# A fused layernorm, attention and gated feed-forward block: reworked staging, with weight loads issued in batches as TensorE advances

## What was changed

- Opening: the scales' row becomes 128 rows, cleared by GpSimd, loaded after the biases; the matmul that spreads it follows 3 warm-up matmuls instead of 9, and 9 more follow it instead of 7. The 3 before block 0 are gone. Biases are split by GpSimd instead of ScalarE, and their two matmuls come before block 0.
- x is transposed, copied and split in halves of the contraction dimension, not by tile of rows; block 0's matmuls can start with the first half.
- The weights are scaled and split in another order, and attention sits elsewhere in VectorE's order.
- End: the last two downs of tile 1 go in two column halves into other PSUM banks, and what `ps_y` holds of tile 1 by then is added ahead of time.
- Loads: SyncE waits for `g_done`, `u_done`, `qkv_done` or `y_done` before most of the weights.

```diff
...
-WARM_UP, WARM_UP_MORE, WARM_UP_LAST = 9, 7, 3
+WARM_UP, WARM_UP_MORE = 3, 9
...
-    SCALE_AT = {4: [6, 7], 5: [8, 9]} | {n: [n + 4] for n in range(6, NBLK - 4)}
-    SPLIT_AT = {4: [6], 5: [7, 8]} | {n: [n + 3] for n in range(6, NBLK - 3)}
-    DN_AT = {4: [2, 3], 5: [4, 5]} | {n: [n] for n in range(6, NBLK - 2)} | {NBLK - 2: [NBLK - 2, NBLK - 1]}
+    SCALE_AT = {4: [7], 5: [8, 9], 6: [10], 7: [11], 9: [12], 10: [13]}
+    SPLIT_AT = {n: [n + 2] for n in range(4, NBLK - 2)}
+    DN_AT = {4: [2, 3]} | {n: [n - 1] for n in range(5, NBLK - 3)} | {NBLK - 3: [NBLK - 4, NBLK - 3], NBLK - 2: [NBLK - 2, LAST]}
...
-        scale_row = sb("scale_row", [1, NBLK * SCALES])
+        scale_row = sb("scale_row", [P, NBLK * SCALES])
...
+        KB_HALVES = (slice(0, KB // 2), slice(KB // 2, KB))
+        x_turned = [b.rearrange("p (kb t) -> p kb t", t=T) for b in (ps_y[:, 0], ps_u[:, 1])]
...
+        OUT_PIECES = [(0, slice(0, E), ps_y[:, 0]), (1, slice(0, E // 2), ps_kv[:, 0, 0:E // 2]),
+                      (1, slice(E // 2, E), ps_scale[:, 0:E // 2])]
...
-            for n in range(1, 4):
+            load_gate_up(1)
+            sp.wait_ge(xn_dve_done, 1)
+            load_gate_up(2)
+            sp.wait_ge(g_done, 1)
+            load_gate_up(3)
+            sp.dma_start(wkv[:], wkv_all).then_inc(wkv_in, 16)
+            sp.wait_ge(u_done, 1)
+            sp.dma_start(wq_raw[:], wq).then_inc(wq_in, 16)
+            load_gate_up(4)
+            sp.wait_ge(g_done, 3)
+            load_down(0)
+            load_down(1)
+            sp.wait_ge(g_done, 4)
+            load_gate_up(5)
+            load_gate_up(6)
+            load_down(2)
+            sp.wait_ge(qkv_done, 1)
+            load_down(3)
+            load_gate_up(7)
+            sp.wait_ge(g_done, 5)
+            load_gate_up(8)
+            sp.wait_ge(y_done, 1)
+            load_down(4)
+            load_gate_up(9)
+            for n in range(10, NBLK):
+                sp.wait_ge(y_done, n - 7)
+                load_down(n - 5)
                 load_gate_up(n)
-            sp.dma_start(wkv[:], wkv_all).then_inc(wkv_in, 16)
-            sp.dma_start(wq_raw[:], wq).then_inc(wq_in, 16)
-            for n in range(4, NBLK):
-                load_gate_up(n)
-                load_down(n - 4)
-            for n in range(NBLK - 4, NBLK):
+            for n in range(NBLK - 5, NBLK):
+                sp.wait_ge(y_done, n - 2)
                 load_down(n)
-            for i, (t, cols) in enumerate(OUT_PIECES):
+            for i, (t, cols, _) in enumerate(OUT_PIECES):
                 sp.wait_ge(acc_done, i + 1)
                 sp.dma_start(out_tiles[t][:, cols], acc[:, t, cols]).then_inc(stored, 16)
...
-            def transpose_tile(t):
-                for kb in range(KB):
-                    last = pe.transpose(ps_y[:, t, kb * P:(kb + 1) * P], xn[:, t, kb * P:(kb + 1) * P], ident[:])
+            def transpose_half(half):
+                for t in (1, 0):
+                    if t:
+                        pe.wait_ge(xn_dve_done, 1)
+                    else:
+                        pe.wait_ge(xn_act_done, 1)
+                    for i in range(KB // 2):
+                        kb = KB_HALVES[half].start + i
+                        last = pe.transpose(x_turned[half][:, i, t * P:(t + 1) * P], xn[:, t, kb * P:(kb + 1) * P], ident[:])
                 last.then_inc(t_done, 1)
 
             def spread_scales():
                 pe.wait_ge(scales_in, 16)
                 pe.wait_ge(ones_set, 1)
-                pe.matmul(ps_scale[:, 0:NBLK * SCALES], ones[0:1, :], scale_row[:], start=True, stop=True
+                pe.matmul(ps_scale[:, 0:NBLK * SCALES], ones[:], scale_row[:], start=True, stop=True
                           ).then_inc(scale_spread, 1)
 
+            def keys_values_queries_of(t):
+                return ps_y[:, t, 0:QKV] if t else ps_kv[:].rearrange("p t n -> p (t n)")[:, 0:QKV]
+            def spread_biases():
+                pe.wait_ge(bias_lo_done, 1)
+                for t in range(TILES):
+                    pe.matmul(keys_values_queries_of(t), ones_r[:], bias_parts[:], start=True, stop=False)
             def keys_values_queries(t):
                 cols = slice(t * P, (t + 1) * P)
-                to = ps_y[:, t, 0:QKV] if t else ps_kv[:].rearrange("p t n -> p (t n)")[:, 0:QKV]
-                pe.wait_ge(bias_lo_done, 1)
-                pe.matmul(to, ones_r[:], bias_parts[:], start=True, stop=False)
+                to = keys_values_queries_of(t)
...
             def first_gate_up():
 
-                pe.wait_ge(xhi_act_done, 1)
-                pe.wait_ge(xhi_dve_done, 1)
-                for p, (w, xt) in enumerate(((gu_hi, xT_hi), (gu_hi, xT_lo), (gu_lo, xT_hi))):
-                    for m, ps_m, done in ((GATE, ps_g, g_done), (UP, ps_u, u_done)):
-                        if p == 0:
-                            pe.wait_ge(gu_hi_done, gu_count(0, m))
-                        if p == 1 and m == GATE:
-                            pe.wait_ge(xlo_done, TILES)
-                        if p == 2:
-                            pe.wait_ge(gu_lo_done, gu_count(0, m))
-                        for kb in range(KB):
-                            last = pe.matmul(ps_m[:, 0, 0:T], w[:, 0, m, kb * P:(kb + 1) * P], xt[:, kb, :],
-                                             start=(p == 0 and kb == 0), stop=(p == 2 and kb == KB - 1))
-                        if p == 2:
-                            last.then_inc(done, 1)
+                for w, xt, m, first, final in ((gu_hi, xT_hi, GATE, True, False), (gu_hi, xT_hi, UP, True, False),
+                                               (gu_lo, xT_hi, GATE, False, False), (gu_hi, xT_lo, GATE, False, True),
+                                               (gu_hi, xT_lo, UP, False, False), (gu_lo, xT_hi, UP, False, True)):
+                    ps_m, done = (ps_g, g_done) if m == GATE else (ps_u, u_done)
+                    if first:
+                        pe.wait_ge(gu_hi_done, gu_count(0, m))
+                    if w is gu_lo:
+                        pe.wait_ge(gu_lo_done, gu_count(0, m))
+                    if xt is xT_lo and m == GATE:
+                        pe.wait_ge(xlo_done, 2)
+                    for kb in range(KB):
+                        if first and m == GATE and kb == 0:
+                            pe.wait_ge(xhi_dve_done, 1)
+                        if first and m == GATE and kb == KB // 2:
+                            pe.wait_ge(xhi_act_done, 1)
+                        last = pe.matmul(ps_m[:, 0, 0:T], w[:, 0, m, kb * P:(kb + 1) * P], xt[:, kb, :],
+                                         start=first and kb == 0, stop=final and kb == KB - 1)
+                    if final:
+                        last.then_inc(done, 1)
...
-            def down_tile(n, t, first=False, final=False):
+            def down_tile(n, t, to, cols=slice(0, E), first=False, final=False):
                 for i, (h, w) in enumerate(down_parts(n)):
-                    last = pe.matmul(ps_y[:, t, :], h[:, t * P:(t + 1) * P], w, start=first and i == 0,
+                    last = pe.matmul(to, h[:, t * P:(t + 1) * P], w[:, cols], start=first and i == 0,
                                      stop=final and i == 2)
                 return last
 
...
                     pe.wait_ge(kv_moved, 1)
                 wait_down(n)
                 for t in range(TILES):
-                    last = down_tile(n, t, first=n == 0)
+                    last = down_tile(n, t, ps_y[:, t], first=n == 0, final=n == LAST - 2 and t == 1)
                 last.then_inc(y_done, 1)
 
             def last_downs():
 
                 wait_down(LAST - 1)
-                down_tile(LAST - 1, 0)
-                wait_down(LAST)
-                down_tile(LAST, 0, final=True).then_inc(tile_done, 1)
-                down_tile(LAST - 1, 1)
-                down_tile(LAST, 1, final=True).then_inc(tile_done, 1)
+                pe.wait_ge(att_ops, VALUES_READ)
+                pe.wait_ge(gu_scaled, gu_count(LAST, UP))
+                for t, cols, to in OUT_PIECES:
+                    down_tile(LAST - 1, t, to, cols, first=t == 1)
+                    if t == 0:
+                        wait_down(LAST)
+                    down_tile(LAST, t, to, cols, final=True).then_inc(tile_done, 1)
 
             pe.wait_ge(warm_up_set, 1)
             warm(WARM_UP)
             spread_scales()
             warm(WARM_UP_MORE)
             pe.wait_ge(ident_set, 1)
-            pe.wait_ge(xn_dve_done, 1)
-            transpose_tile(1)
-            pe.wait_ge(xn_act_done, 1)
-            transpose_tile(0)
-            warm(WARM_UP_LAST)
+            for half in range(2):
+                transpose_half(half)
+            spread_biases()
...
+            act.dma_start(scale_row[0:1, :], scales).then_inc(scales_in, 16)
             act.wait_ge(eps_set, 1)
             nc.scalar.activation(warm[:, 0:1], eps[:], ACT.Sqrt, bias=eps[:])
-            bias_hi()
...
```

(99 more changed lines are left out.)

## The program it belongs to

```python
def layernorm(x): return (x - mean(x)) / sqrt(var(x) + 1e-5)
xn = layernorm(x)                                   # x [2, 1024, 512]
q = einsum('bse,edh->bsdh', xn, Wq) + bq            # Wq [512, 16, 32]
k = einsum('bse,edh->bsdh', xn, Wk) + bk            # Wk, Wv [512, 16, 8], each head used 4 times
v = einsum('bse,edh->bsdh', xn, Wv) + bv
attn = softmax(einsum('bsdh,bseh->bsde', q, k) / sqrt(16))   # within one row: 16 x 16
o = einsum('bsde,bseh->bsdh', attn, v)
g, u = xn @ (w1 * s1).T, xn @ (w3 * s3).T           # 1792 x 512, one scale for each 128 x 128 block
y = (silu(g) * u) @ (w2 * s2).T                     # 512 x 1792
return x + o + y
```

## The kernel as it stood

| what | value |
|---|---|
| time, median of 2 runs | 84.73 us (84.56 to 84.9) |
| the profiled execution's own time | 84.61 us |
| its span (slowest core; others 81.2 to 82.8) | 82.9 us |
| busy: TensorE, VectorE, ScalarE, GpSimd | 92%, 73%, 69%, 69% |
| span 0 to 14 us: DMA | 236 GB/s |
| span 24 to 36 us: TensorE busy, DMA | 12.00 of 12 us, 330 GB/s |
| span 36 to 77 us: TensorE busy | 39.14 of 41 us |
| DMA of x, 256 KB each: issue to landing | 3.2 us |
| ScalarE on one down weight: four scalings, one high part | 1.19 us, 0.62 us |
| first matmul of block 0 starts | 11.72 us |
| TensorE waits for VectorE's `h_lo`, in all | 1.0 us |
| TensorE waits for GpSimd's `dn_lo`, in all | 0.9 us |

### Profiler output for the unedited kernel

How to read it: one execution, slowest core, us unless ns; L and a number is a source line. 1 busy time by engine, 2 the same in 40 slices (tenths; PEclk the granted TensorE clock), 3 DMA queues, 4 the chain that set the end, 5 groups by cost and what they waited for, 6 DMA issues and landing times.

```text
span 82.9 us, 1376 instructions; the slowest of 8 cores (81.2 to 82.9 us)
## 1 busy us (share of the span) xinstructions
PE 76.4 (92%) x475; PEld 65.3 (79%) x475; DVE 60.1 (73%) x80; ACT 57.1 (69%) x125; POOL 57.3 (69%) x42
## 2 busy tenths in 40 slices
PE   3999999999999999995999999999979998999950
PEld 1333769999987998894898989999878987899820
DVE  0186579948998607981995999999999999804250
ACT  1555497867443491799999998969999973983000
POOL 6000873999999849399999999998479994074000
PEclk9999999999999999999999999999999999999998
DMA  0949999999999999999994000000000000000033
GB/s 23 273 114 303 330 298 328 308 312 306 369 342 308 322 339 332 343 328 321 337 301 131 5 0 0 0 0 8 0 0 0 0 0 0 0 8 0 0 124 130
DMA packets 5240, 13.77 MB, mean 166 GB/s; under 512 B 589, under 2 KB 882, under 8 KB 5106
## 3 DMA queue, kind: packets, MB, share of 16 engines
q1 hardware_dynamic: 5184, 13.63, 52.4%
q10 hardware_dynamic: 50, 0.06, 0.3%
HBM read 13.16 MB, written 0.52 MB: 165 GB/s over the span
## 4 chain that ended last, share of the span: by engine, by line
PE 49%; DVE 23%; issue 12%; ACT 12%; POOL 1%; DVEq 1%; ACTq 0%; POOLq 0%
PE ps_u L248 11%; PE ps_g L189 9%; PE ps_g L248 9%; DVE w_raw L545 7%; PE ps_y L259 7%; ACT w_raw L355 6%; ACT gu_hi L348 4%; PE ps_kv L216 3%; PE ps_y L216 3%; DVE wq_raw L618 3%; DVE scores L600 3%; DVE ps_u L557 3%; PE ps_g L233 2%; DVE h_lo L563 2%; DVE wq_raw L595 2%
## 5 line engine op out<-in xcount | busy, mean ns | idle before, releaser
L439 POOL TENSOR_TENSOR gu_lo<-w_raw,gu_hi 128x1024 fp32r<-128x1024 f32 x11 | 27.4, 2492 | 4.3 <-ACT gu_hi L348 4.3
L444 POOL TENSOR_TENSOR dn_lo<-w_raw,dn_hi 128x512 fp32r<-128x512 f32 x14 | 18.1, 1297 | 4.6 <-ACT dn_hi L365 4.6
L355 ACT ACTIVATE w_raw<-w_raw,scale 128x128 f32<-128x128 f32 x48 | 15.4, 395 | 0.0
L563 DVE TENSOR_TENSOR h_lo<-ps_u,h_hi 128x256 fp32r<-128x256 f32 x14 | 5.9, 420 | 10.1 <-ACT h_hi L386 10.1
L545 DVE TENSOR_TENSOR w_raw<-w_raw,ps_scale 128x1024 f32<-128x1024 f32 x11 | 13.2, 1213 | 0.0
L348 ACT CAST gu_hi<-w_raw 128x1024 fp32r<-128x1024 f32 x11 | 11.6, 1054 | 2.2 <-DVE w_raw L545 2.2
L259 PE MATMUL ps_y<-dn_hi,h_hi 128*128 128x512 f32 x28 | 11.1, 397 | 0.9 <-POOL dn_lo L444 0.9
L259 PE MATMUL ps_y<-dn_lo,h_hi 128*128 128x512 f32 x28 | 11.0, 393 | 0.0
L259 PE MATMUL ps_y<-dn_hi,h_lo 128*128 128x512 f32 x28 | 10.9, 390 | 0.0
L365 ACT CAST dn_hi<-w_raw 128x512 fp32r<-128x512 f32 x14 | 8.7, 621 | 1.8 <-DVE w_raw L550 1.4
L248 PE MATMUL ps_u<-xT_hi,gu_hi 128*128 128x256 f32 x52 | 8.6, 287 | 1.0 <-DVE h_lo L563 1.0
(11 more groups left out here) (99 smaller groups left out, 133.3 us busy)
## 6 DMA issues: line engine op xcount, KB each, us to landing
w_raw<-w_all SPq DMA_DIRECT2D x13, 512.0 KB, 15.4
w_raw<-w_all SPq DMA_DIRECT2D x16, 256.0 KB, 14.9
wq_raw<-wq SPq DMA_DIRECT2D x1, 1024.0 KB, 13.4
acc<-x SPq DMA_DIRECT2D x2, 256.0 KB, 3.2
wkv<-wkv_all SPq DMA_DIRECT2D x1, 512.0 KB, 11.1
out<-acc SPq DMA_DIRECT2D x1, 256.0 KB, 2.2
out<-acc SPq DMA_DIRECT2D x2, 128.0 KB, 1.8
bias_raw<-biases ACTq DMA_DIRECT2D x1, 54.0 KB
```

What stands on the lines that cost most here:

```text
L355: last = nc.scalar.mul(w, w, scale[:, n, s:s + 1])
L439: nc.gpsimd.tensor_tensor(gu_lo[:, n % GU_RING], w_raw[:, n, GATE:UP + 1], gu_hi[:, n % GU_RING].bitcast(F32), ALU.subtract).then_inc(gu_l ...
L444: nc.gpsimd.tensor_tensor(dn_lo[:, n % DN_RING], w_raw[:, n, DOWN], dn_hi[:, n % DN_RING].bitcast(F32), ALU.subtract).then_inc(dn_lo_done, 1)
L563: nc.vector.tensor_tensor(h_lo[:, n % H_RING], ps_u[:, n % 2, 0:T], h_hi[:, n % H_RING].bitcast(F32), ALU.subtract).then_inc(hlo_done, 1)
```

## Timing with the edit

The edit cost 7.5% of the run time.

The changed kernel takes 91.5 us (median, 90.49 to 93.36) against 84.75 us: ratio 1.0752, 95% interval 1.0715 to 1.0788, so 7.5% slower.

What follows compares the result with a forecast made beforehand. The prediction took TensorE, busy for 92% of the span, to bound the kernel. Gains of 3.2 us from the rework and 2.8 us added by the load batches summed to -0.4 us, so 84.3 us, range 81.7 to 86.6 us.

Steps and rivals of the forecast that it cites:

- Wait for the query weights: Before keys, values and queries: weights issued at about 14 us land near 21 us; with the low part's wait +1.6 us.
- risk in the opening: After three warm-up matmuls TensorE idles and runs transposes and block 0 at its slower clock: another 1 us.
- The last down weight: Near the end: issued only after down(10), landing about 2.8 us later, then scaling and block 13's silu: +1.2 us.
- The rework's gain: Whole kernel: -1.0 us in the opening, -0.7 us biases, -0.4 us end, about 1.1 us won back in the middle.
- The way to slower: Both load waits in full, no gain in VectorE's middle, slower TensorE clock in the opening: 86.8 us.
- its terms (2.6, 1.5 and 1 us): Full load waits for query weights (2.6 us) and last down weight (1.5 us), slower TensorE clock in the opening (1 us).
- the gains in the opening, of the biases and at the end: Block 0 earlier and fewer barriers -1.0 us; bias matmuls moved into the wait for x -0.7 us; one add gone -0.4 us.
- smoother middle: Between 36 and 77 us: of TensorE's 1.9 us of waits the smoother order wins back about 1.1 us.

## Review

### Why the prediction was wrong

It forecast 84.3 us, a small gain; the kernel takes 91.5 us. The main cause of the outcome is that SyncE's waits delay weights which TensorE needs soon, and that TensorE's clock falls after the idle time this makes. With all of these waits taken out of the changed kernel it takes 83.83 us, 0.990 of the kernel before; with the batches put alone into the kernel before, that kernel goes from 84.83 to 97.29 us. The prediction gave the waits 2.8 us and the rest of the change a gain of 3.2 us; measured, the waits cost 7.7 us (83.83 to 91.5) and the rest gains 0.9 us (84.75 to 83.83).

- **The places: right, but not all of them.** It named the query weights ahead of keys, values and queries, and the last down weight. Both are on the chain of the changed kernel. Two stalls and the clock, below, are not in its sum.
- **Wait for the query weights: the step that failed.** The prediction had them issued at about 14 us (14.42 measured) and, at the 330 GB/s of the kernel before, landed near 21 us; it priced the stall at 1.6 us. They landed at 25.01 us on the slowest core, and TensorE waited 3.3 us there. From their issue to their landing DMA moved 254 GB/s, 2.7 million bytes in all, though they and the loads ahead of them are 2.1 million: the others belonged to loads issued behind them, from block 4 on, which the prediction left out. By an estimate from these figures, the lower rate delayed the landing by 1.9 us and the loads behind by 2.3 us. And it varied: issue to landing took from 7.1 to 11.7 us among the eight cores, and the longest was not on the slowest core.
- **Stalls in blocks 2 and 3: missed.** Block 3's weights were issued at 13.5 us and VectorE waited 2.9 us for them. In VectorE's fixed order their scaling stands ahead of work on block 0's hidden values, which the up of block 2 needs, so the late load held up TensorE one block before it used that weight, and once more in block 3: 1.7 us.
- **TensorE's clock: seen as a risk in the opening, missed where it happened.** After the 3.3 us of idle time the granted clock stood at 0.50, and 24 matmuls took 6.97 us instead of 4.16. With that idle time filled with useless matmuls the kernel took 89.35 instead of 91.5 us. The Trainium skill ("TensorE: Matmul & The Clock Gate", "What's actually happening") says that idle time throttles the clock to half rate, and that the window it looks at runs freely and isn't tied to the kernel's start. By that rule which core is hit would be chance, and the traces agree: one core of the changed kernel kept 1.00 through a wait of 3.1 us, while with the first three load waits taken out another fell to 0.50 after an idle gap of 1.85 us. The time is that of the slowest of eight cores, so even such a chance is nearly always paid: in every recorded execution of the changed kernel some core's mean clock was 0.981 or less, in the four of the kernel without load waits none was below 0.991.
- **The last down weight: sized at 1.2 us, cost 1.7 us.** Issued at 77.11 us, it landed 2.53 us later. The prediction had the silu of block 13 behind it; what it overlooked is that in ScalarE's order the high part of block 12's hidden values stands behind it too, so down(12) was late as well as down(13), by 1.0 us. Making the last five down weights wait for a down two blocks earlier gave back 1.7 us. The Trainium skill ("DMA: Bandwidth & Descriptors", "Latency and other measured facts") puts the fixed cost of a DMA at about 2 us; the 2.53 us for 256 KB with nothing else in the queue agree, so most of it is not transfer: at 330 GB/s that would be 0.8 us, an estimate.
- **The rework's gain: 3.2 us forecast, 2.3 us on TensorE and 0.9 us in the time.** Without load waits block 0 starts 0.7 us sooner, as forecast (10.99 against 11.72 us), but takes 0.4 us longer instead of 0.3 us less; its up waits 0.3 us for ScalarE. The stretch of block 1 to keys, values and queries is 0.9 us shorter (0.7 us forecast for the biases), the one from there to the gate of block 13 1.7 us (1.1 us forecast), and the one from that gate to the last matmul 0.6 us longer: the gate waits 0.3 us for GpSimd, and the last downs, cut into halves, take 0.2 us more. At the very end the 0.4 us of one add came in, but the last store landed after 3.4 us instead of 1.8 us.
- **The way to slower that it gave, 86.8 us,** is added up wrong: with the gains in the opening, of the biases and at the end kept, its terms (2.6, 1.5 and 1 us) make 87.7 us. The measured time lies above both.

Sum on the slowest core, by the stretches of the two traces: -0.7 (opening) +5.0 (two stalls in blocks 2 and 3, one ahead of keys, values and queries) +1.7 (lower clock, less the two bias matmuls) -1.7 (smoother middle) +2.2 (last weight 1.7, rework 0.6) -0.5 (end) = +6.0 us of span; 6.75 us of time were measured.

Which wait costs what can't be read off one at a time. With only the first three out the time fell to 88.87 us, not to 85: down weight 2 became the late one. With the first five out and the last ones eased by two blocks it was 83.38 us, though seven batches in between still waited for TensorE.

Open: why DMA moved less with few loads in the queue, and why the last store sometimes takes over 3 us. Neither was tried. The slow store goes with the reworked end: it was seen on 20 of 48 cores in the six traces of kernels that have it, and on none of 16 in the two that don't.

### What to carry to other kernels

A load that waits for a consumer's progress must be issued one landing time, plus the engines' chain behind it, before the need: here 10.6 us for 1 MB, plus 2.3 us of sum and 0.6 us of splitting. Take the landing from a queue as it will be, not from the rate of a full one, and the spread between cores, not the mean. Then follow each engine's fixed order: a late load holds up everything written behind it there. And count a stall of some microseconds on TensorE with the matmuls after it at half the clock.

### What the runs showed of the hardware

- TensorE's granted clock fell after idle times of 1.85 and 3.3 us, and did not after one of 3.1 us. Within one execution, with the last down weights eased, it fell on a core that had waited 1.8 us for its query weights and stayed at 1.00 on one that had waited 3.2 us. At 0.50, twelve matmuls of 384 columns took 4.18 us; at 1.0 they took 2.08 us.
- DMA moved 258 GB/s between 15.5 and 25 us in the changed kernel, and 332 GB/s in the same stretch of the kernel before, both with the DMA engines busy for nearly all of it (0.98 and 0.99). Among the eight cores it was 258 to 308 GB/s and 326 to 335 GB/s.
- The slowest of three stores landed after 3.1 to 3.8 us on seven cores of the kernel without load waits, and after 2.1 us on the eighth. In the kernel before, on all eight, no store took more than 2.2 us.
